# Merge stage in two halves with long, paced gathers; post pass loads in pairs of chunks; gate bias ahead of the first products

### What is the reference?

```python
# x: (2, 96, 96, 96) float32, two layers, each x = x + f(group_norm(x))
# layer 0: project, depthwise conv, selective scan of 16 states in 4 directions,
#   y = y1 + y2 + y3 + y4 ; yn = layer_norm(y) ; out = (yn * silu(z)) @ W_out
# layer 1: four scans over rows, columns and both reversed
def _s6(x, ...):
    u, bc, delta = linear(x, xw, xb), linear(x, bcw, bcb), linear(x, dw, db)
    A_bar = exp(-softplus(delta)); B_bar = (1 - A_bar) * Bm
    h = scan(A_bar, B_bar * u)
    return linear(Cm * h, yw, yb)
y_cat = concatenate([s6(s1), s6(s2), s6(s3), s6(s4)], -1)      # LATENT = 256 each
out = linear(linear(y_cat, mw, mb) * sigmoid(linear(y_cat, gw, gb)), ow, ob)
```

### What does the change do?

The quarter is merged in two halves of three pieces. x of the first half and the first pass's states of the first half are gathered in 8 gathers of 1152 columns, one for every three scans, under the second pass's last scans. After the barrier come 12 gathers of 384 columns for the second pass's states of the first half, unpaced, and 12 of 1152 columns for the whole second half, each after a given number of finished mix groups (four a piece). The low parts of the states are written over the states themselves, so that the gathers wait for no ring. In the post pass sums, z and x are loaded for two chunks in one transfer each, into two slots of two chunks; the last two chunks are loaded singly. The gate bias is computed before layer 1's first products. After the last scan ScalarE and VectorE split x first, then the weights; before, ScalarE rounded the weights while the scans still ran, and TensorE waited for the split weights ahead of C; now it waits ahead of the first mix.

```diff
-IN_RING, N_RING, G_RING, LATE_RING = 4, 2, 3, 4
+N_RING, G_RING = 2, 3
-YRING = 3
+HALF_PIECES = PIECES // 2
...
+        post_loads = [(c, 2) for c in range(0, NCH - 2, 2)] + [(NCH - 2, 1), (NCH - 1, 1)]
+        def load_of(c):
+            return min(c // 2, NCH // 2 - 1) + (c == NCH - 1)
...
+            def load_sums(u):
+                c, count = post_loads[u]
+                at, q, n_ = bass.ds(post[c] * T, count * T), u % 2, count * T
+                wait(sp, post_turned, stage_done(u - 2, 2))
...
+            load_late(0)
+            for u in range(1, len(post_loads)):
+                if u + 1 < len(post_loads):
+                    load_sums(u + 1)
+                load_late(u)
...
-            def gather(to, rows, column, arrived):
-                numbers = bass.IndirectOffsetOnAxis(ap=picked[0:to.shape[0], column:column + 1], axis=0)
-                pool.indirect_dma_start(to, None, rows, numbers).then_inc(arrived, 16)
+            def gather(to, of, pieces, column, arrived):
+                rows = of.rearrange("o c (q t) -> (o c q) t", t=pieces * TM)
+                numbers = (picked if pieces == 1 else picked_thirds)[0:to.shape[0], column:column + 1]
+                pool.indirect_dma_start(to, None, rows, bass.IndirectOffsetOnAxis(ap=numbers, axis=0)).then_inc(arrived, 16)
             def gather_states(ct, s):
-                wait(pool, y_split, 2 * NDIR * (s - YRING + 1))
                 for k in range(NDIR):
-                    gather(m_y[ct][s % YRING][:, k, :], rows_h[ct], s * NDIR + k, merge_in[ct][s])
+                    pace()
+                    gather(y_half[ct][s][:, k, :], h_d[ct], HALF_PIECES, s * HALF_PIECES * NDIR + k, merge_in[ct][-1 if s else 0])
+            def gather_second(m):
+                for k in range(NDIR):
+                    gather(y_piece(y_half, 1, m, k), h_d[1], 1, m * NDIR + k, merge_in[1][m])
+            def gather_x1(s):
+                for d in range(NDIR):
+                    lowest = (s + 1) * HALF_PIECES - 1 if d % 2 else s * HALF_PIECES
+                    pace()
+                    gather(x_half[s][:, d, :], x1_d, HALF_PIECES, (PIECES + lowest) * NDIR + d, merge_x1_in[s])
...
-            gather_first_half(0)
+            steps = iter(range(2 * NDIR))
+            def pace():
+                pool.wait_ge(l1_scanned, first_half + 3 * next(steps))
+            gather_x1(0)
+            gather_states(0, 0)
             barrier(pool, 3)
-            gather_states(1, 0)
-            for s in range(1, PIECES):
-                gather_first_half(s)
-                gather_states(1, s)
+            steps = iter(range(3 * NDIR))
+            def pace():
+                wait(pool, merge_psum, next(steps) * 2 // 3)
+            for m in range(HALF_PIECES):
+                gather_second(m)
+            gather_x1(1)
+            gather_states(0, 1)
+            gather_states(1, 1)
...
+            act.wait_ge(l1_scanned, len(scans))
+            high_x(0)
             act.wait_ge(merge_weights_in, 16)
             for i in range(2 * NDIR):
                 act.copy(w_hi[:, i, :], m_w[:, i, :]).then_inc(weight_high, 1)
...
+            gate_bias()
             for ct in range(NPASS):
                 for r in range(NR):
                     i = ct * NR + r
-                    if i == 2:
-                        gate_bias()
```

More of the change, by code:

```diff
@@ L100 @@
 TM = LQ // PIECES
-YRING = 3
+HALF_PIECES = PIECES // 2
 K_ID, K_REV, K_GM, K_MEAN, K_EPS, K_ONE = 0, 128, 256, 256 + C, 384 + C, 385 + C
 K_END = K_ONE + 1
-ARENA = 48384
+ARENA = 48640
 IMAGE_PIECES = 6
@@ L172, in vmamba_then_s6 @@
         one_row = sb("one_row", [1, 128])
+        picked_thirds = ctx.enter_context(nc.sbuf_tensor("picked_thirds", [128, 2 * NDIR * PIECES], mybir.dt.uint32))
         dg = sb("dg", [128, 2, 128])
@@ L239, in vmamba_then_s6 @@
         f_wt = f_wt.rearrange("p (k m) -> p k m", k=2)
-        (o_n, o_g, o_z) = lay(L, [N_RING * TB * D, G_RING * 2 * T, LATE_RING * 2 * T])
-        (o_in,) = lay(at_first_u, [IN_RING * 4 * T])
-        o_in = o_in.rearrange("p (q i j t) -> p q i j t", q=IN_RING, i=2, j=2)
+        (o_n, o_g, o_z) = lay(L, [N_RING * TB * D, G_RING * 2 * T, 2 * 4 * T])
+        (o_in,) = lay(at_first_u, [2 * 8 * T])
+        o_in = o_in.rearrange("p (q i j t) -> p q i j t", q=2, i=2, j=2)
         o_n = o_n.rearrange("p (q b c) -> p q b c", q=N_RING, b=TB)
-        o_g, o_z = (v.rearrange("p (q j t) -> p q j t", q=q, j=2) for v, q in ((o_g, G_RING), (o_z, LATE_RING)))
+        o_g, o_z = (v.rearrange("p (q j t) -> p q j t", q=q, j=2) for v, q in ((o_g, G_RING), (o_z, 2)))
         second, l_0 = lay(0, [2 * L, 2 * L])
@@ L262, in vmamba_then_s6 @@
         at_first, at_tail = 2 * L, 4 * L + 8 * 128
-        m_w, _, _, *early = lay(at_first, [WEIGHTS] * 3 + [PIECE] * 4)
-        m_w = m_w.rearrange("p (k m) -> p k m", k=8)
[L265 to L275, removed]
@@ L276, in vmamba_then_s6 @@
-        assert at_y_hi + 4 * PIECE <= ARENA and at_y_lo + 4 * PIECE <= at_first
-        c_weights = l_w[:, 3 * LAT:4 * LAT]
-        x_hi, x_lo = (part_at(f"x_{i}", at_first + i * PIECE, [C, NDIR, TM]) for i in range(2))
-        c_hi, c_lo = (part_at(f"c_{i}", at_first + 2 * PIECE + i * LAT, [C, LAT]) for i in range(2))
-        assert 2 * PIECE + 2 * LAT <= WEIGHTS
+        at_y, HALF_LOAD = at_first + 2 * WEIGHTS, HALF_PIECES * PIECE
+        x_late, y0_late, *y1 = lay(0, [HALF_LOAD] * 4)
+        _, m_w, y0_early, x_early = lay(at_first, [WEIGHTS, WEIGHTS, HALF_LOAD, HALF_LOAD])
@@ new lines, in vmamba_then_s6 @@
+        at_c = at_y + 2 * HALF_LOAD
+        _, _, _, m_g, m_p = lay(at_tail, [PIECE, 2 * PIECE, 2 * PIECE, 2 * TM, 2 * TM])
+        at_x_hi, at_y_hi, at_x_lo = at_tail, at_tail + PIECE, at_tail + 5 * PIECE + 4 * TM
+        assert at_c + 2 * LAT <= 4 * L and at_x_lo + PIECE <= ARENA
+        m_w = m_w.rearrange("p (k m) -> p k m", k=8)
+        w_hi, w_lo = (part_at(f"w_{i}", at_first + i * WEIGHTS, [128, 8, 2 * LAT]) for i in range(2))
+        y_half = [[v.rearrange("p (k t) -> p k t", k=NDIR) for v in y] for y in ((y0_early, y0_late), y1)]
@@ new lines, in vmamba_then_s6 @@
+        y_low = [[part_at(f"y_low_{ct}_{s}", at, [128, NDIR, HALF_PIECES * TM]) for s, at in enumerate(at_)]
+                 for ct, at_ in enumerate(((at_y, HALF_LOAD), (2 * HALF_LOAD, 3 * HALF_LOAD)))]
+        y_hi = [part_at(f"y_hi_{q}", at_y_hi + q * 2 * PIECE, [128, 2 * NDIR, TM]) for q in range(2)]
+        m_g, m_p = (v.rearrange("p (j t) -> p j t", j=2) for v in (m_g, m_p))
+        x_half = [v[0:C].rearrange("p (k t) -> p k t", k=NDIR) for v in (x_early, x_late)]
+        x_hi, x_lo = (part_at(f"x_{i}", at, [C, NDIR, TM]) for i, at in enumerate((at_x_hi, at_x_lo)))
@@ new lines, in vmamba_then_s6, with by_ways, x_piece, x_out @@
+        c_weights = l_w[:, 3 * LAT:4 * LAT]
+        c_hi, c_lo = (part_at(f"c_{i}", at_c + i * LAT, [C, LAT]) for i in range(2))
+        def by_ways(v):
+            return v.rearrange("p (e o) t -> p e o t", o=2)
+        def x_piece(m):
+            m, v, last = m % HALF_PIECES, x_half[m // HALF_PIECES], 2 * HALF_PIECES - 1
+            return v.rearrange("p (e o) (u t) -> p e (o u) t", o=2, t=TM)[:, :, m:last - m + 1:last - 2 * m, :]
+        def x_out(m):
+            return x_half[m // HALF_PIECES][:, 0, m % HALF_PIECES * TM:(m % HALF_PIECES + 1) * TM]
@@ L284, in vmamba_then_s6, with y_piece @@
+        def y_piece(of, ct, m, k):
+            return of[ct][m // HALF_PIECES][:, k, m % HALF_PIECES * TM:(m % HALF_PIECES + 1) * TM]
         bank = [ctx.enter_context(nc.psum_tensor(f"bank{i}", [128, T], F32)) for i in range(8)]
@@ L368, in vmamba_then_s6 @@
         y_stored = sem("y_stored")
-        post_in = [sem(f"post_in_{q}") for q in range(IN_RING)]
-        post_z_in = [sem(f"post_z_in_{q}") for q in range(LATE_RING)]
+        post_in = [sem(f"post_in_{q}") for q in range(2)]
+        post_z_in = [sem(f"post_z_in_{q}") for q in range(2)]
         d_added = sem("d_added")
@@ L409, in vmamba_then_s6 @@
         x1_split = sem("x1_split")
-        merge_in = [[sem(f"merge_in_{ct}_{p}") for p in range(PIECES)] for ct in range(NPASS)]
-        merge_x1_in = [sem(f"merge_x1_in_{p}") for p in range(PIECES)]
+        thirds = sem("thirds")
+        merge_in = [[sem(f"merge_in_{ct}_{p}") for p in range((2, 4)[ct])] for ct in range(NPASS)]
+        merge_x1_in = [sem(f"merge_x1_in_{p}") for p in range(2)]
         merge_c_psum = sem("merge_c_psum")
@@ L509, in folded, with place, stage_done @@
             return divmod(c - 1, NPASS + 1) if 1 <= c <= NDIR * (NPASS + 1) else None
-        def in_slot(c):
-            return c % IN_RING
+        post_loads = [(c, 2) for c in range(0, NCH - 2, 2)] + [(NCH - 2, 1), (NCH - 1, 1)]
+        def load_of(c):
+            return min(c // 2, NCH // 2 - 1) + (c == NCH - 1)
+        def place(c, back=False):
+            u = load_of(c)
+            first, count = post_loads[u]
```

(90 more changed lines are left out.)

2 lines of the change are left out of this document (removed).

### What does the profiler show before the change?

One profiled execution on the slowest core, in us unless ns is written; L12 is line 12 of the kernel. 1 busy time (PEld: TensorE's weight loads), 2 busy tenths in 40 slices (PEclk: granted clock), 3 DMA queues, 4 the chain that ended last, 5 costly groups with the idle time before them and its releaser, 6 DMA issues.

```text
span 2880.2 us, 43004 instructions; the slowest of 8 cores (2828.8 to 2880.2 us)
## 1 busy us (share of the span) xinstructions
PE 2264.5 (79%) x13450; PEld 1634.7 (57%) x13450; DVE 2612.6 (91%) x2494; ACT 2361.4 (82%) x3884; POOL 2308.5 (80%) x925
## 2 busy tenths in 40 slices
PE   5978888888888888888888888788786688870289
PEld 1746666666666666666666666666565544430279
DVE  5979999999999999999999999999999865999334
ACT  3469999999999999999999999999998854688222
POOL 2359999999999999999999999999999733301530
PEclk9999999999999999999999999999999977965589
DMA  3431112111111121211211111112111286447420
GB/s 89 132 92 49 56 49 63 52 49 56 51 57 56 42 67 42 60 52 49 67 53 49 52 48 54 51 46 60 38 49 48 66 212 160 160 170 250 137 65 11
DMA packets 86073, 216.55 MB, mean 75 GB/s; under 512 B 13964, under 2 KB 18966, under 8 KB 85239
## 3 DMA queue, kind: packets, MB, share of 16 engines
q1 hardware_dynamic: 80820, 200.36, 23.0%
q0 software_dynamic: 4224, 12.98, 1.6%
q10 hardware_dynamic: 804, 0.46, 0.1%
HBM read 137.04 MB, written 76.71 MB: 74 GB/s over the span
## 4 chain that ended last, share of the span: by engine, by line
ACT 15%; PE 13%; issue 11%; DVE 9%; POOL 9%; DMA 1%; another core or an unknown queue 0%; SPq 0%; DVEq 0%; ACTq 0%; POOLq 0%
POOL arena L767 7%; ACT bank L958 6%; ACT arena L968 4%; DVE arena L1273 4%; PE bank L1779 3%; PE bank L1629 3%; DVE arena L1361 2%; PE bank L1624 2%; PE bank L1745 2%; ACT arena L1091 1%; DVE arena L1261 1%; ACT arena L944 1%; PE bank L1764 1%; POOL arena L746 1%; ACT arena L908 1%
## 5 line engine op out<-in xcount | busy, mean ns | idle before, releaser
L1273 DVE TENSOR_TENSOR_SCAN arena<-bank,carry,arena 128x512 f32<-128x512 f32 x1728 | 2046.2, 1257 | 12.5 <-POOL arena L767 6.0
L767 POOL TENSOR_TENSOR arena<-arena 128x1536 f32<-128x1536 f32 x576 | 1966.6, 3439 | 0.0
L1629 PE MATMUL bank<-cst,arena 128*128 128x128 f32 x10512 | 1344.5, 276 | 366.2 <-DVE arena L1273 179.2
L1629 PEld LDWEIGHTS bank<-cst,arena 128*128 128x128 f32 x10512 | 1159.7, 141 | 781.0 <-DVE arena L1273 593.6
L958 ACT ACTIVATE bank<-arena,aneg 128x512 f32<-128x512 f32 x1728 | 1199.7, 694 | 112.3 <-DVE arena L1273 108.7
L968 ACT ACTIVATE arena<-bank,cct 128x384 f32<-128x384 f32 x1152 | 652.5, 566 | 4.7 <-PE bank L1629 4.0
L1624 PE MATMUL bank<-arena,cst 128*128 128x512 f32 x612 | 313.5, 594 | 0.7 <-ACT arena L908 0.7
L1361 DVE TENSOR_TENSOR_SCAN arena<-arena 128x768 f32<-128x768 f32 x88 | 155.5, 1809 | 7.1 <-DMA h_d<-arena 2.9
L1745 PE MATMUL bank<-arena 96*128 96x384 f32 x288 | 130.6, 616 | 33.6 <-DVE arena L1344 31.8
L746 POOL TENSOR_TENSOR arena<-arena 128x1024 f32<-128x1024 f32 x54 | 127.2, 2355 | 32.3 <-DVE arena L1235 32.3
L1779 PE MATMUL bank<-y,w 128*128 128x384 f32 x576 | 113.2, 347 | 42.1 <-issue 42.1
(11 more groups left out here) (147 smaller groups left out, 1685.7 us busy)
## 6 DMA issues: line engine op xcount, KB each, us to landing
arena<-bc_d SPq DMA_DIRECT2D x144, 512.0 KB, 4.2
h_d<-arena SPq DMA_DIRECT2D x96, 384.0 KB, 2.3
arena<-u_d SPq DMA_DIRECT2D x36, 256.0 KB, 3.7
z_d<-arena SPq DMA_DIRECT2D x18, 256.0 KB, 2.0
u_d<-arena SPq DMA_DIRECT2D x4, 1152.0 KB, 6.0
arena<-u_d SPq DMA_DIRECT2D x36, 128.0 KB, 3.8
yf_d<-arena SPq DMA_DIRECT2D x18, 256.0 KB, 5.2
yb_d<-arena SPq DMA_DIRECT2D x18, 256.0 KB, 5.2
```

Of the source, the lines that this page charges most:

```text
L767: pool.tensor_tensor(dbu[:, g % DBU_RING, ks, :], du[:, c % 2, ks, :], b, ALU.mult).then_inc(dBu_ready, 1)
L1273: dve.tensor_tensor_scan(h[:, g % H_RING, k, :], DA[k % 2][:, :], dbu[:, g % DBU_RING, k, :], carry[:, n, k:k + 1], ALU.mult, ALU.add).the ...
L1629: return pe.matmul(to, of, ident, start=first, stop=True, is_transpose=True, skip_group_check=True)
```

### How long did it take before?

| | before |
|---|---|
| time, median of 3 (lowest, highest) | 2893.14 us (2892.56, 2905.11) |
| profiled execution, its own time | 2882.04 us |
| its span, slowest core (core 3) | 2880.2 us |
| die 0, median of its cores | 2875.9 us, clock 0.950 |
| die 1, median of its cores | 2832.0 us, clock 0.955 |
| VectorE busy | 2612.6 us (91%) |
| TensorE busy | 2264.5 us (79%) |
| indirect gathers, GpSimd | 24 of x and 48 of states, about 1.05 us each to issue |
| layer 1 projections (L1745), TensorE | 288 products, 616 ns mean |
| merge products (L1779), TensorE | 576 products, 347 ns mean, 42.1 us of idle before them |

### What happened to the run time?

Change in run time: -1.1%.

| | before | after |
|---|---|---|
| time, median (lowest, highest) | 2892.85 us (2882.14, 2905.11), 4 runs | 2857.06 us (2850.27, 2863.60), 4 runs |
| ratio to before, 95% interval | | 0.9888 [0.9849, 0.9927] |
| profiled execution, span of the slowest core | 2880.2 us (core 3) | 2848.5 us (core 1) |

The kernel became 36 us faster, 1.1%. The prediction was 2842 us with a range of 2815 to 2876. A second measurement of the same kernel, on another chip, gave 2852.64 us beside 2885.97, ratio 0.9864 [0.9831, 0.9897]. Medians are of all runs of a kernel; ratios leave out the slow ones, in which one die ran at a lower clock and over 1% longer than the other, or which lay over 1.5% above the fastest.

A forecast was written before the change was run, and what follows sets the result against it. The prediction took the merge, where unpaced gathers hold up the slow die's cores, as where time can be won. From 2893 us it took 42 (merge), 3 (gate bias) and 6 (loads), giving 2842 us, range 2815 to 2876.

The forecast's parts named there:

- the mechanism forecast: Merge after the last scan: gathers issued without pacing nearly stop TensorE on the slow die, whose cores end 44 to 51 us later.
- Pacing as the reason: Merge: long gathers wait for finished mix groups, so if TensorE crawls, traffic stops and the crawl ends itself; about 42 us.
- The size of the merge's gain: Merge after the last scan: 50 us less 5 to 10 us of stall kept, about 42 us gained.
- Loads for two chunks: Pass summing the scan directions and residual: paired, earlier loads cut VectorE's 19.4 us wait for sums; 6 us gained.
- Gate bias first: Start of the second layer: six products of 0.616 us no longer stand ahead of the bias; about 3 us gained.
- Weights split after the scans: After the last scan: high and low parts of the weights both come there, in a pipeline; about evens out.
- The way to the other side: TensorE starved as before, 3.5 MB more gathered under the scans delays them 15 us; 2900 to 2908 us; slower 0.06.
- the carrying stage: The merge, from about 2676 us to the end, named as where time can be won; about 42 us.

### Why was the prediction right, and where a term was off?

**Main cause.** Before, TensorE of one die's four cores stood nearly still for 35 to 50 us at the start of the merge, issuing single products with some 2.5 us of idle between them, while GpSimd issued 44 short gathers one behind the other. The change ends this: the merge on the core that was slowest took 191.7 us before and 156.8 after, while the undisturbed die needs 141 to 143 us before and 140 to 146 after. That the gathers do this was the mechanism forecast, and it is shown by runs: putting short gathers without a pace back into the changed kernel brought merges of 182 to 190 us back on one die (2879.30 and 2885.72 us in its two comparable runs, beside 2885.97); adding nothing but the pace to the kernel before gave 28.8 us (2858.46 beside 2887.26, ratio 0.9888).

**Pacing as the reason.** The forecast said that the crawl ends because the gathers wait for finished products. That step was only half right. With the pace taken out of the changed kernel the time was 2852.4 us, no worse. Pace and length each suffice alone; without both the standstill returns. It was also argued that traffic starves TensorE, and that does not fit: long gathers without a pace move 225 to 239 GB/s, with 2.4 to 3.0 MB of issued gathers not yet moved, and leave a standstill of 4 to 11 us on one die, while short ones at about 140 GB/s, with at most 0.4 MB not yet moved, bring the full one. What goes with it is how long GpSimd issues gathers without a break: 55 to 60 us with 44 to 48 short ones, 31 us with 12 short and 12 long, and the single products end at most 11 us after the last of the run. No experiment changed the issuing without changing size or pace, so this is a reading of the traces and not shown as the cause.

**The size of the merge's gain.** This is the term that was mis-sized. 42 us were forecast (50 less 5 to 10 of remaining stall). Loads and bias alone gave 13.4 us (2873.81 beside 2887.26, ratio 0.9954), the whole change ratios of 0.9888 and 0.9864 in two measurements, 32 to 39 us, so about 19 to 26 us are the merge's. In the profiles the four cores of the die that had stood still gained 29.5 to 41.9 us in the merge. What was left was little stall: TensorE of these cores sat idle for 29.5 to 42.2 us in the first 95 us of the merge before, and for 1 to 2 us after (3 to 9 in the second measurement). On cores 2 and 3 it ran at a granted clock of 0.81 to the end, at 172 products in 35 us instead of 196. That makes their merge 156.5 and 156.8 us where cores at 1.00 take 140 to 142 (145.9 on one), about 15 us. The forecast took the undisturbed die's clock for the disturbed one, which no row supported.

**Where the lower clock comes from.** It is not the price of the ended stall alone. It came in pairs of cores and also far from the merge: in the kernel before with the pace, cores 0 and 1 were granted 0.81 for some 400 us in layer 0, and their last state scan ended near 2318 us instead of 2299. The kernel before has a lower clock in some runs too: in two of seven on one chip the die without a standstill had 0.919 to 0.937, and its slowest core took 2858.2 and 2864.7 us instead of 2833.6 to 2844.0. There it cost nothing, as the other die took 2886 us and more. With the standstill gone, that die is no longer hidden. The changed kernel took 2844.47 us in its one run with 0.954 or more on every core, and 2850.27 to 2863.61 in the seven others, each with one die at 0.945 or less.

**Loads for two chunks.** 6 us were forecast. The post pass took 124.7 us in the mean of the eight cores before, 121.9 in the changed kernel's first profile, 116.1 in its second and 115.4 with loads and bias alone, so 2.8, 8.6 and 9.3 us less: the forecast lies between. It went less through the wait for loads (19.4 us before, 14.3 after on one core) than was argued; TensorE's clock in the pass differs between profiles as well (0.62 to 0.88 on single cores, with passes of 135.7 and 108.6 us at those two ends), so a single profile doesn't give this term.

**Gate bias first.** 3 us were forecast, by the six products that no longer stand ahead. The first gate did come 3.9 us earlier, but the products are then waited for instead, and the first scan came only 1.4 us earlier. The delay moved.

**Weights split after the scans.** It was forecast to even out; it gave 0.9 us (10.6 to 9.7 us on every core).

**The way to the other side.** Gathers of 3.5 MB more under the scans were to hold them up by 15 us in that case. The 3.5 MB were a slip: 1.38 MB were gathered there before and 4.13 after, by the software DMA queue of core 3, so 2.75 more. They held nothing up: layer 1's scans took 229.2 us before and 228.7 after in the mean.

**The total.** 51 us were forecast, 36 measured. 2857 us lies in the range of 2815 to 2876, and the sign and the carrying stage were right. The merge's gain came out at about half its forecast by the times, and a term of the clock was missing. Which core is the slowest changed with it: after the change it is one whose merge gained 41.9 us, nearly the forecast, and whose post pass took 135.7 us (122.4 before) at a mean clock of 0.62. The hit owes something to luck: the runs with a lower clock took 6 to 19 us more than the one without, and no term of the sum priced that.

### What carries over to other kernels?

When one die's cores crawl with single instructions far apart and "issue" as the only releaser, look whether GpSimd issues gathers one behind the other at that time, and compare with a core of the other die. Keep such runs short, by issuing gathers as work finishes or by making each longer; one of the two was enough here (ratios of 0.9888 for the pace alone and 0.9874 for the whole change without it), and a single wait on the old kernel, with the paired loads and the bias, gave as much as the rebuilt merge (0.9860 and 0.9864). When the slower die is mended, price the rest at what the other one takes over several runs, its lower clocks included, and not at one profile's best core: here 0.81 instead of 1.00 on two cores, 15 us of their merge.

### What was not expected of the hardware?

- The standstill strikes all four cores of one die and none of the other with the same gathers at the same rate (141 and 135 GB/s in the first 35 us, kernel before, cores 3 and 4), and which die it is went with the chip: with the kernel before, cores 4 to 7 took longest in all seven runs on one chip, cores 0 to 3 in all seven on another.
- It goes with many short gathers issued without a break and not with many bytes on the way: at most 0.4 MB in the standstill, 2.4 to 3.0 MB where long gathers left one of 4 to 11 us or none.
- VectorE is held too: on core 3 before, its second piece began after 49.7 us of idle, at 2752.5 us, although by 2702.8 us about as many gather bytes had moved as on core 4, where it began at once (2702.6 us). What holds the two engines, the stream of instructions or the signals of landed gathers, the records don't show; no experiment tried to tell them apart. One trace speaks against missing instructions: core 0 of the kernel before took in a 16 KB packet of the instruction queue q8, of which one comes for about every 256 matmuls and weight loads, at 2714.5 us and issued single products until 2752.
- A granted clock of 0.81 on two cores of a die for over 100 us while the other two are at 1.00, in the merge on cores 2 and 3 and in layer 0 on cores 0 and 1 as well. What selects the cores and the time stays open.
